# Two adjacency layers and experts: third layer in float32 with the tokens stationary, and another order at the beginning, the handover and the end

### What does this kernel compute?

```python
def _slconv(x, adj, S, W):                    # S is adj, so the weighting is adj * adj
    support = jnp.einsum('bnf,fh->bnh', x, W)
    return jnp.einsum('nm,bmh->bnh', adj * S, support)

h = relu(_slconv(layernorm(x), adj, adj, W1))  # 128 -> 256
h = relu(_slconv(h, adj, adj, W2))             # 256 -> 512
x = x + _slconv(h, adj, adj, W3)               # 512 -> 128, the third layer
t = layernorm(x)
probs = softmax(t @ gate_w + gate_b)           # the best of 8 experts for each token
idx = argmax(probs); pos = place of the token in its expert's buffer (1,280 places)
hmid = relu(buf @ w1[e] + b1[e])               # 128 -> 512
y = (hmid @ w2[e] + b2[e]) * (prob * kept)     # 512 -> 128
out = x + nan_to_num(y)
```

### What does the change do?

1. The third layer takes its input (`h2`) in float32, not in two parts, as the stationary operand, 128 tokens at a time, and the float32 weights as the moving one; the result lies token by feature. The copy to `u_t`, the four transposes, the four low parts of `h2` and the cutting of the weights are gone.
2. At the beginning the first product is done in two halves in two banks, each cut into parts for itself; the cutting of weights stands elsewhere; the first product of the second group has moved into the first step.
3. In the last step the transposes of the first expert block stand after the last part of the third layer, and VectorE's routing is cut in two around the low part of that block.
4. The last two blocks are finished and scattered one tile at a time. GpSimd's drains stand after blocks 6, 11 and 16, not 7 and 14.

```diff
             def layer_d(g, k):
                 act.wait_ge(d_done, J2 * g + k + 1)
-                nc.scalar.activation(h2_h[:, k, :], ps_d[k % 2][:, :], ACT.Relu).then_inc(h2_h_set, 1)
+                nc.scalar.activation(h2[:, k, :], ps_d[k % 2][:, :], ACT.Relu).then_inc(h2_set, 1)
 
             def layer_e(g):
                 act.wait_ge(e_done, g + 1)
-                nc.scalar.copy(u_t[:, :], ps_e[:, :]).then_inc(u_t_set, 1)
-            def layer_e_turned(g):
-                act.wait_ge(u_done, g + 1)
                 high(u_h[:, :], ps_e[:, :], u_h_set)
...
-            def layer_d(g, k):
-                dve.wait_ge(h2_h_set, J2 * g + k + 1)
-                v.scalar_tensor_tensor(h2_l[:, k, :], ps_d[k % 2][:, :], 0.0, h2_h[:, k, :].bitcast(F32),
-                                       ALU.max, ALU.subtract).then_inc(h2_l_set, 1)
...
                 for k in chunks:
-                    pe.wait_ge(h2_l_set, J2 * g + k + 1)
-                    op = split(ps_e[:, :], gw3_h[:, k, :], gw3_l[:, k, :], h2_h[:, k, :], h2_l[:, k, :],
-                               k == 0, k == J2 - 1)
+                    pe.wait_ge(h2_set, J2 * g + k + 1)
+                    for j in range(GB):
+                        cols = slice(j * P, (j + 1) * P)
+                        op = mm(ps_e[:, cols], h2[:, k, cols], gw3[:, k, :], start=k == 0 and j == 0,
+                                stop=k == J2 - 1 and j == GB - 1)
...
-            def layer_e_turned(g):
-                pe.wait_ge(u_t_set, g + 1)
-                for j in range(GB):
-                    op = nc.tensor.transpose(ps_e[:, j * P:(j + 1) * P], u_t[:, j * P:(j + 1) * P], ident[:, :])
-                op.then_inc(u_done, 1)
...
+            def layer_a_first():
+                for half, (_, bank, done, _, _) in enumerate(first_a):
+                    for j in range(2 * half, 2 * half + 2):
+                        pe.wait_ge(xn_set, j + 1)
+                        op = mm(bank[:, j * P:(j + 1) * P], xn[:, j, :], at_f[:, :], start=True, stop=True)
+                    op.then_inc(done, 1)
...
-            layer_a(0)
-            keep_clock(ps_e, 4)
+            layer_a_first()
+            keep_clock(ps_e, 2)
             pe.wait_ge(w_high, 1)
             pe.wait_ge(w_low, 1)
-            layer_b(0)
-            keep_clock(ps_e, 3)
+            layer_b(0, range(GB // 2))
+            layer_b(0, range(GB // 2, GB))
+            keep_clock(ps_e, 1)
             layer_c(0)
-            layer_a(1)
-            pe.wait_ge(small_in, 48)
-            nc.tensor.transpose(ps_s[:, 0:E * FC], b1_in[:, :], ident[0:E * FC, 0:E * FC]).then_inc(b1_done, 1)
...
-                if not first and not last:
+                if first:
+                    pe.wait_ge(small_in, 48)
+                    nc.tensor.transpose(ps_s[:, 0:E * FC], b1_in[:, :], ident[0:E * FC, 0:E * FC]).then_inc(b1_done, 1)
+                if not last:
                     layer_a(i + 1)
...
                     layer_e(i, range(1, 3))
-                    pe.wait_ge(xn2_t_set, i - THIRDS)
-                    transposes(0)
                     gate_logits(i - 1)
                     layer_e(i, range(3, J2))
+                    transposes(0)
                     hidden(0, 0)
-                    layer_e_turned(i)
                     gate_counts(i - 1)
...
                 if last:
                     norm(0)
+                    route_begin(g)
                     xe_low(0)
+                    route_end(g)
+                    route_prob(g)
...
+        def parts(n):
+            if n < NB - 2:
+                return [slice(2 * h, 2 * h + 2) for h in halves(n)]
+            return [slice(t, t + 1) for t in range(TILES[n])]
...
-            for h in halves(NB - 1):
+            for h in range(len(parts(NB - 1))):
                 finish(NB - 1, h)
```

More of the change, by code:

```diff
@@ L105, in adj_gnn_moe_kernel @@
         gw3 = sb("gw3", [P, J2, P])
-        gw3_h = sb("gw3_h", [P, J2, P], F32R)
-        gw3_l = sb("gw3_l", [P, J2, P], F32R)
         gate_sb = sb("gate_sb", [P, E])
@@ L132, in adj_gnn_moe_kernel @@
         ah_l = sb("ah_l", [P, J1, W], F32R)
-        h2_h = sb("h2_h", [P, J2, W], F32R)
-        h2_l = sb("h2_l", [P, J2, W], F32R)
-        u_t = sb("u_t", [P, W])
+        h2 = sb("h2", [P, J2, W])
         u_h = sb("u_h", [P, W], F32R)
@@ L207, in adj_gnn_moe_kernel @@
         a_done, ax_h_set, ax_l_set = sem("a_done"), sem("ax_h_set"), sem("ax_l_set")
+        a_half_done, ax_half_h_set, ax_half_l_set = sem("a_half_done"), sem("ax_half_h_set"), sem("ax_half_l_set")
         b_done, h1_set = sem("b_done"), sem("h1_set")
         c_done, ah_h_set, ah_l_set = sem("c_done"), sem("ah_h_set"), sem("ah_l_set")
-        d_done, h2_h_set, h2_l_set = sem("d_done"), sem("h2_h_set"), sem("h2_l_set")
-        e_done, u_t_set, u_done, u_h_set, u_l_set = sem("e_done"), sem("u_t_set"), sem("u_done"), sem("u_h_set"), sem("u_l_set")
+        d_done, h2_set = sem("d_done"), sem("h2_set")
+        e_done, u_h_set, u_l_set = sem("e_done"), sem("u_h_set"), sem("u_l_set")
         f_done, x1_set = sem("f_done"), sem("x1_set")
@@ L228, in adj_gnn_moe_kernel @@
         y_cut_set, y_inf_set, y_fixed = sem("y_cut_set"), sem("y_inf_set"), sem("y_fixed")
+        HALF = W // 2
+        first_a = [(slice(0, HALF), ps_a, a_half_done, ax_half_h_set, ax_half_l_set),
+                   (slice(HALF, W), ps_d[0], a_done, ax_h_set, ax_l_set)]
         block = ctx.enter_context(nc.Block())
@@ L257, in y_place, with parts_before @@
             return (ps_s, *ps_y)[(at - halves_before(2)) % 3], 0
+        def parts(n):
+            if n < NB - 2:
+                return [slice(2 * h, 2 * h + 2) for h in halves(n)]
+            return [slice(t, t + 1) for t in range(TILES[n])]
+        def parts_before(n):
+            return sum(len(parts(m)) for m in range(n))
         def spans(n):
@@ L452, in results @@
                         pool.wait_ge(x1_out[g % ROWS], 16 * uses(g, ROWS))
-                for h in halves(n):
-                    pool.wait_ge(res_set, halves_before(n) + h + 1)
-                    for t in range(2 * h, 2 * h + 2):
+                for h, part in enumerate(parts(n)):
+                    pool.wait_ge(res_set, parts_before(n) + h + 1)
+                    for t in range(part.start, part.stop):
                         nc.gpsimd.indirect_dma_start(
@@ L462, in _ @@
                 results(n)
-                if n in (7, 14):
+                if n in (6, 11, 16):
                     nc.gpsimd.drain()
@@ L478, in load_x @@
                 act.dma_start(xin[g % 2][:, :, :], src).then_inc(x_in[g % 2], 16)
-            act.wait_ge(gw1_in, 16)
-            high(gw1_h[:, :], gw1[:, :], w_high)
             act.wait_ge(at_done, 1)
@@ L484, in _ @@
             high(at_h[:, :], ps_f[:, 0:P], at_split)
+            act.wait_ge(gw1_in, 16)
+            high(gw1_h[:, :], gw1[:, :], w_high)
             def layer_a(g):
@@ L538, in ln1_apply @@
                                          scale=rstd1[:, j:j + 1]).then_inc(xn_set, 1)
-            layer_a(0)
+            for cols, bank, done, high_set, _ in first_a:
+                act.wait_ge(done, 1)
+                high(ax_h[:, cols], bank[:, cols], high_set)
             act.wait_ge(gw2_in, 16)
-            for j in range(J1):
-                high(gw2_h[:, j, :], gw2[:, j, :], w_high)
+            high(gw2_h[:, 0, :], gw2[:, 0, :], w_high)
             layer_b(0)
+            high(gw2_h[:, 1, :], gw2[:, 1, :], w_high)
             layer_c(0)
-            layer_a(1)
-            act.wait_ge(gw3_in, 16)
-            high(gw3_h[:, :, :], gw3[:, :, :], w_high)
             def w1_high(e):
@@ L575, in times_prob @@
                                           scale=taken[n % RING][:, t, ROW_PROB:ROW_PROB + 1])
-                if t % 2:
+                if any(part.stop == t + 1 for part in parts(n)):
                     op.then_inc(y_set, 1)
@@ L605, in step @@
                     layer_b(i + 1, range(1, 2))
-                if last:
-                    xe_high(0)
                 if 0 <= i - 1 < THIRDS:
@@ L611, in step @@
                     ln1_apply(i + 2)
-                if i - 1 >= THIRDS:
+                if i - 1 >= THIRDS and not last:
+                    gate_exp(i - 1)
+                if last:
+                    xe_high(0)
                     gate_exp(i - 1)
@@ L719, in _ @@
             v.tensor_tensor(adj_sq[:, :], adj_sb[:, :], adj_sb[:, :], ALU.mult).then_inc(sq_done, 1)
+            ln1_apply(0)
             dve.wait_ge(gw1_in, 16)
@@ L722, in _ @@
             low(gw1_l[:, :], gw1[:, :], gw1_h[:, :], w_low)
[L723 to L726, removed]
             def layer_a(g):
@@ L799, in route, with route_begin @@
             def route(g):
+                route_begin(g)
+                route_end(g)
+            def route_begin(g):
                 first_back = g == NG - BACK
@@ L811, in route, with route_end @@
                                 ).then_inc(below_set, 1)
```

(91 more changed lines are left out.)

### Where does the old version spend its time?

One profiled execution on the slowest core, in us unless ns is written; L12 is line 12 of the kernel. 1 busy time (PEld: TensorE's weight loads), 2 busy tenths in 40 slices (PEclk: granted clock), 3 DMA queues, 4 the chain that ended last, 5 costly groups with the idle time before them and its releaser, 6 DMA issues. The chain is left out here.

```text
span 400.4 us, 7762 instructions
## 1 busy us (share of the span) xinstructions
PE 385.1 (96%) x2661; PEld 339.5 (85%) x2661; DVE 310.1 (77%) x1158; ACT 260.5 (65%) x553; POOL 181.5 (45%) x191
## 2 busy tenths in 40 slices
PE   7999999999999999999999998999999999999990
PEld 6888888888888888888888877999799999989890
DVE  5677977987897898897887776779786777676772
ACT  3566476567567567567557433566888888788760
POOL 2221244334334425435434450357777366655665
PEclk9999999999999999999999998999999999999996
DMA  7961524424423423330320206105312132311001
GB/s 225 348 228 54 154 85 133 133 65 123 138 74 108 139 84 96 88 98 22 88 63 12 61 21 162 31 12 140 107 47 67 32 83 60 103 47 34 4 16 40
DMA packets 50200, 36.27 MB, mean 91 GB/s; under 512 B 4644, under 2 KB 44554, under 8 KB 50160
## 3 DMA queue, kind: packets, MB, share of 16 engines
q1 hardware_dynamic: 39216, 25.98, 22.1%
q0 software_dynamic: 4608, 6.64, 5.2%
q10 hardware_dynamic: 6336, 3.15, 2.6%
HBM read 19.52 MB, written 19.17 MB: 97 GB/s over the span
## 5 line engine op out<-in xcount | busy, mean ns | idle before, releaser
L456 POOL DMA_INDIRECT out<-y,res_row x80 | 81.4, 1017 | 43.8 <-issue 27.3
L413 POOL DMA_INDIRECT slots<-row,slot_no x64 | 64.6, 1010 | 38.6 <-DVE slot_no L888 17.6
L505 ACT ACTIVATE h_h<-bank 128x512 fp32r<-128x512 f32 x64 | 38.3, 598 | 60.0 <-PE bank L1143 60.0
L1338 PE MATMUL bank<-w_sb,hid 128*128 128x128 f32 x640 | 76.1, 276 | 0.1
L1338 PEld LDWEIGHTS bank<-w_sb,hid 128*128 128x128 f32 x640 | 73.6, 192 | 0.7 <-ACT hid L585 0.5
L585 ACT ACTIVATE hid<-bank,b_t 128x512 f32<-128x512 f32 (+1 forms) x100 | 55.9, 602 | 19.2 <-PE bank L1143 18.9
L1139 PE MATMUL bank<-ah_h,gw_h 128*128 128x512 f32 x128 | 53.6, 418 | 0.3 <-DVE h_l L735 0.2
L420 POOL TENSOR_TENSOR row<-ve,minus_half 128x4 f32<-128x4 f32 x16 | 16.3, 1021 | 77.8 <-DVE ve L775 77.7
L1140 PE MATMUL bank<-ah_h,gw_l 128*128 128x512 f32 x128 | 50.6, 395 | 0.0
L1143 PE MATMUL bank<-ah_l,gw_h 128*128 128x512 f32 x128 | 50.5, 395 | 0.0
L735 DVE SCALAR_TENSOR_TENSOR h_l<-bank,h_h 128x512 fp32r<-128x512 f32 x64 | 43.5, 681 | 2.2 <-ACT h_h L505 2.2
(11 more groups left out here) (150 smaller groups left out, 899.4 us busy)
## 6 DMA issues: line engine op xcount, KB each, us to landing
slots<-no_row SPq DMA_DIRECT2D x4, 1320.0 KB, 8.5
row<-in_x SPq DMA_DIRECT2D x16, 256.0 KB, 3.0
out<-row SPq DMA_DIRECT2D x16, 256.0 KB, 2.4
taken<-slots SPq DMA_DIRECT2D x15, 264.0 KB, 2.9
xin<-in_x ACTq DMA_DIRECT2D x12, 256.0 KB, 2.6
w_in<-in_L_ffn_w SPq DMA_DIRECT2D x8, 256.0 KB, 3.7
w_sb<-in_L_ffn_w SPq DMA_DIRECT2D x8, 256.0 KB, 3.9
taken<-slots SPq DMA_DIRECT2D x10, 132.0 KB, 2.7
```

The lines of the kernel that those rows point to most:

```text
L413: nc.gpsimd.indirect_dma_start(out=slots, out_offset=bass.IndirectOffsetOnAxis(slot_no[g % ROWS][:, j:j + 1], 0), in_=row[g % ROWS][:, j, ...
L456: nc.gpsimd.indirect_dma_start(out=out_rows, out_offset=bass.IndirectOffsetOnAxis(res_row[n % YR][:, t:t + 1], 0), in_=y[n % YR][:, t, :], ...
L505: nc.scalar.activation(h2_h[:, k, :], ps_d[k % 2][:, :], ACT.Relu).then_inc(h2_h_set, 1)
L1338: op = mm(dst, hid[:, k, t * P:(t + 1) * P], w2_sb[:, e, k, :], start=k == 0 and t == 2 * half and col == 0, stop=k == FC - 1 and t == 2 * ...
```

### How fast was the old version?

| | |
|---|---|
| median of three runs | 404.87 us (403.1 to 404.96) |
| the profiled execution: time, span | 402.11 us, 400.4 us |
| PE busy | 385.1 us, 96% of the span |
| DVE busy | 310.1 us, 77% |
| ACT busy | 260.5 us, 65% |
| POOL busy | 181.5 us, 45% |
| mean granted TensorE clock | 0.987 |

### What did the forecast say?

TensorE was taken to bound the kernel nearly everywhere, with VectorE having slack. Third layer +5.6 us, handover -2.4, beginning -1.2 and end -0.7 sum to +1.3 us: 406.2 us forecast, range 402.8 to 409.2 us.

### Did it help?

Run time went up by 1.5%.

The changed kernel takes 409.96 us (median of 4 runs, 409.87 to 410.26) against 404.03 us for the kernel before in the same comparison (4 runs, 403.1 to 404.96): the ratio is 1.0148, 95% interval 1.0116 to 1.018. It is 1.5% slower, and the interval lies wholly above 1. The profiled execution has a span of 408.1 us, against 400.4 us before, so 7.7 us have to be found; that is more than the 5.9 us between the medians, because the profiled execution of the kernel before (402.11 us) was faster than its median. The kernel before varied more than the others: its median was 404.03 us in this comparison, 402.55 us (400.65 to 404.89) in the next and 401.57 us (400.81 to 404.35) in the last, so ratios to it are compared only within one comparison, and across comparisons the argument goes by the traces.

The account below looks back on a forecast made before the run.

Parts of the forecast that it names:

- The likeliest case: Whole kernel: time within 0.5% of before, chance 0.44; faster by over 0.5% had 0.2, slower by over 0.5% had 0.36.
- The step that failed: TensorE's third layer: float32 takes 3.56 us for 3.24 us, 0.3 to 0.4 us more a group, 5.6 us for all sixteen.
- the beginning: Start of the kernel: half a product ready before 9.64 us and no waits for low parts of h2, 1.2 us saved.
- the end: Last scatter on GpSimd, at 395.89 us before, starts about 0.7 us sooner tile by tile; 0.7 us saved.
- VectorE's slack: Stretches from 20 to 200 us: TensorE is busy throughout, VectorE has slack, so work leaving VectorE is worth nothing by itself.
- The handover: First expert block: gate and third layer fill TensorE's 1.70 us wait, about 1 us of wait remains, 2.4 us saved.

### Why was the prediction wrong?

The forecast was 406.2 us, in a range of 402.8 to 409.2 us; 409.96 us was measured, above the range. The likeliest case was given as no change within 0.5%, and the kernel is 1.5% slower.

**The step that failed.** The forecast counted twelve split matmuls and four transposes of TensorE (2.80 + 0.44 = 3.24 us) against 32 float32 instructions of 0.111 us (3.56 us), and so 0.3 to 0.4 us more in a group, "while VectorE has slack". The counts and the sizes were right: the third layer takes 3.57 us instead of 2.80 us, 0.77 us more. What failed is the 0.44 us taken off for the transposes. In twelve of the steps, those in which VectorE also takes statistics for a later group, TensorE could not use that time. Between the gate's logits and the low part of u (the third layer's result), VectorE works without a pause for 3.38 us, in the kernel before as after, and TensorE, which reads the chosen experts and the low part of u out of this stretch, can't close the step sooner. With the copy and the transposes taken out of the kernel before, and nothing else, its steps stayed at 14.77 us, with a wait of 0.26 us for the chosen experts in each of twelve. In the changed kernel TensorE takes 2.64 us from the gate to the counting matmuls in a step with this wait, and 2.21 us in the thirteenth, which has none: the difference is the time of the transposes. So twelve steps cost 0.76 us each instead of 0.33 us, some 5 us more than was forecast. The two profiled executions differ by 7.7 us where the forecast had 1.3 us; of these 6.4 us too little, the layer makes some 5 us and the beginning (below) 1.8 us, and the end goes the other way by 0.4 us.

**The main cause of the outcome** is thus the third layer: put alone into the kernel before, it gives 410.0 us, the time of the whole change. It has two halves. One is TensorE's own: float32 takes 0.77 us more than the split. The other is that the 0.44 us saved in return is swallowed by VectorE's stretch; moving 0.5 us of statistics out of this stretch, and nothing else, took the changed kernel from 409.96 to 406.16 us, and its steps from 15.53 to 15.21 us.

**VectorE's slack was read from its share of the whole.** It was busy 310.1 of 400.4 us before, 68.93 of the 80 us from 40 to 120 us. The change took 34.3 us of work from it, but none from this stretch. Its idle time grew ahead of the stretch: the row in which VectorE starts on the logits has 1.85 us of idle time before it in the changed kernel and 0.63 us in the one before, and an earlier one in the step (`xn_t`) 2.14 us against 1.28 us, while the stretch itself is 3.38 us in both (113.51 to 116.89 and 103.30 to 106.68 us). These are its first and last rows, before and after:

```profile
113.51 0.26 DVE L833 TENSOR_REDUCE logit<-bank 128x32 f32<-128x96 f32 x1 [0.63 <-PE bank L1278]
...
116.21 0.68 DVE L665 TENSOR_TENSOR u_l<-bank,u_h 128x512 fp32r<-128x512 f32 x1
```

```profile
103.30 0.26 DVE L839 TENSOR_REDUCE logit<-bank 128x32 f32<-128x96 f32 x1 [1.85 <-PE bank L1298]
...
106.00 0.68 DVE L670 TENSOR_TENSOR u_l<-bank,u_h 128x512 fp32r<-128x512 f32 x1
```

**The beginning** was to give 1.2 us, by half a product that is ready sooner. Against the kernel with the third layer alone, the new order is 0.34 us ahead where the first group's u meets the adjacency (27.78 against 28.12 us), and 0.61 us behind at the same place of the second group (44.21 against 43.60 us). The half product did come sooner: the product with its parts starts at 8.81 us instead of 9.64 us. The second layer's starts at 12.65 us instead of 14.75 us, but 0.9 us of that is the second group's first product, which now stands behind it. What was won mostly went again: two reads of low parts come 0.32 us after the matmul before them, not 0.23 us, and the cutting of the gate's weights, moved ahead of the low part of u, makes TensorE wait 0.68 us; put behind it, in a kernel that also had the statistics moved, the time was 405.08 instead of 406.16 us. The sign of this term was wrong: 0.6 us lost for 1.2 us gained.

**The handover** was to give 2.4 us, apart from the third layer, by filling the 1.70 us in which TensorE waited for the first expert block with the gate and the last part of the third layer. The last step is 2.2 us shorter with the layer's own cost in it, so the size was about right; but the order has no part in that. With the third layer alone, in the old order, the last step is 14.76 us, 2.9 us shorter than before, and with the order changed 15.52 us: the order costs 0.76 us. That the forecast's size came out is luck. Its wait moved from the expert block to the parts of it, as the forecast said (0.78 us for the high part). What the forecast took for the cost of the old order, an idle time of 1.70 us, was for the most part a late load in the execution that was profiled: the first expert block, asked for at 240.19 us, is there for VectorE at 244.34 us, 4.15 us later; in the kernel with the third layer alone it takes 2.86 us (250.67 to 253.53), in the one before without the copy and the transposes 2.87 us, and there TensorE waits 0.45 and 0.6 us; in the changed kernel the load takes 2.80 us. The old order was the same in the first three of these, so the order alone did not make the load late; what did stays open, and so does how often it happens to the kernel before, whose other executions have no trace. TensorE was idle for 1.70 us and then ran at a lower granted clock (0.91 from 240 to 260 us); with the third layer alone and in the changed kernel it was 1.00 there. That the one brought the other fits, and was not tried by itself.

**The end** was to give 0.7 us, by a last scatter that starts sooner tile by tile, and gave 1.1 us, counted from the start of the last group's product of u with the adjacency (146.50 against 147.62 us; the third layer alone has 147.79 us). The sign was right, the mechanism only in part: from there the last scatter starts 0.4 us sooner (404.32 - 261.60 = 142.72 us against 395.89 - 252.78 = 143.11 us). The other 0.7 us lie between its start and the end of the span (3.8 us against 4.5 us), which the forecast did not speak of and no experiment took apart. The beginning (+0.6 us), the handover (+0.8 us) and the end (-1.3 us) cancel against the third layer alone, which is why it gives the time of the whole change.

A word on the float32 product itself. Its instructions start 0.111 us apart and there are two for each 128 columns, 0.222 us for 128 by 128 by 128, while a 128x512 split needs three instructions 0.233 us apart. A chunk is then 4 x 0.222 = 0.89 us in float32 and 0.70 us split. The Trainium skill ("FP8 and Floating Point Precision", TensorE Precision Notes) has float32 as four passes through the array, and the Trainium skill's "TensorE: Matmul & The Clock Gate" (Wait — 56ns, not 53.3ns?) has 55.6 ns from start to start for 128 columns: an estimate of four times that is 0.222 us, and the trace agrees.

### What carries over to other kernels?

Time taken from the busiest engine is worth nothing where another engine's unbroken stretch of work closes the same step; before counting it, look for the instructions that read the other engine's results, and for the gap between each write and its read (0.07 us here for the chosen experts, where no list of waits shows anything, against 0.06 us where TensorE does wait). When the move of one operation makes a wait vanish and the time stays, look at what the same engine owes next: only work that leaves the whole stretch counts. And an idle time that stands once in a trace may be that execution's own; a second trace with the same order around it tells.

### What did the runs show of the hardware beyond this?

On VectorE, the last two short operations of the routing, of which the second (`chosen`) reads the result of the first (`top_cand`), start 0.61 us apart in the changed kernel (104.55 to 105.16), with the statistics' aggregation (0.38 us) and a small addition (0.17 us) between them. With these two moved behind the low part of the next product, they start 0.21 us apart (104.98 to 105.19). So taking 0.55 us of work out from between them shortened this place by 0.40 us only, and since the work came back in the same stretch, that grew from 3.38 to 3.53 us, 0.15 us in each step, and the kernel from 409.96 to 411.74 us.
